# Turning x in the next step, between the turn of x1 and picks 3 and 4

## What was changed

`turn_x(s)` stood behind chunk 2 of `layer1` in step s, ahead of `pick_first(s + 1)`; it now stands in step s + 1, behind `turn_x1(s)` and ahead of picks 3 and 4. `spread_x(s)`, which stood at the end of VectorE's step s, now stands in step s + 1 behind product 2 and the low part of chunk 1, ahead of product 3. The last step's turn and spread stand in the tail.

```diff
@@ tensor
                 fill(s, 0)
                 if s:
                     turn_x1(s - 1)
+                    turn_x(s - 1)
                 pe.wait_ge(first_ready, s + 1)
                 wait_free(s, 0)
                 pick(s, 3)
...
                 layer1(s, 2)
-                turn_x(s)
                 if s + 1 < STEPS:
                     wait_free(s, 3)
                     pick_first(s + 1)
...
             top_layers(6, 0)
             turn_x1(end)
+            turn_x(end)
             top_layers(6, 1)
             multiply_layers(end, 0)
@@ vector
                     multiply_fields(s, c)
                     if c:
                         take_low(s, c - 1)
-                spread_x(s)
+                    if s and c == SMALL_AT:
+                        spread_x(s - 1)
+            spread_x(STEPS - 1)
```

## The program it belongs to

```python
e = jnp.stack([tbl_0[ids[:, 0]], ..., tbl_38[ids[:, 38]]], axis=1)      # [1024, 39, 16]
X0 = Xi = e
for W in (W0, W1):                                                    # 39*39 -> 128, 39*128 -> 128
    z = jnp.einsum('bmd,bnd->bdmn', X0, Xi)
    z = z.reshape(z.shape[0], z.shape[1], M0 * Xi.shape[1])
    Xi = jnp.einsum('bdp,po->bod', z, W)
    res.append(Xi)
z = jnp.sum(jnp.concatenate(res, axis=1), axis=-1)                    # [1024, 256]
h = jnp.concatenate([z, dense_ctx], axis=1)
h = jnp.maximum(h @ W_top1 + b_top1, 0.0)
h = jnp.maximum(h @ W_top2 + b_top2, 0.0)
y = h @ W_top3
```

## Baseline

| | |
|---|---|
| time, median of 3 runs | 460.38 us (459.86 to 460.52) |
| the profiled execution: its time, its span | 459.01 us, 457.2 us |
| TensorE (PE), busy | 423.2 us (93%) |
| VectorE (DVE), busy | 324.5 us (71%) |
| ScalarE (ACT), busy | 231.1 us (51%) |
| GpSimd (POOL), busy | 304.5 us (67%) |
| chain that ended last | PE 80%, POOL 12%, issue 4% |

### Its profile

How to read it: one execution, slowest core, us unless ns; L and a number is a source line. 1 busy time by engine, 2 the same in 40 slices (tenths; PEclk the granted TensorE clock), 3 DMA queues, 4 the chain that set the end, 5 groups by cost and what they waited for, 6 DMA issues and landing times.

```text
span 457.2 us, 7147 instructions
## 1 busy us (share of the span) xinstructions
PE 423.2 (93%) x2536; PEld 287.2 (63%) x2536; DVE 324.5 (71%) x524; ACT 231.1 (51%) x460; POOL 304.5 (67%) x324
## 2 busy tenths in 40 slices
PE   4358778899999999999999999999999999999997
PEld 1025444566677666766676766666676676766796
DVE  2577878688876888688876888588877878588400
ACT  1325544455565556455565556455564556455423
POOL 5777777777777777777777777777777777730000
PEclk9768999799999999999999999999999999999999
DMA  7221222200000000000000000000000000000000
GB/s 202 64 55 31 55 55 54 53 8 6 8 7 9 8 6 6 8 8 8 8 6 8 8 6 8 7 8 8 7 8 7 8 8 6 6 5 2 0 1 2
DMA packets 17811, 8.92 MB, mean 20 GB/s; under 512 B 6568, under 2 KB 16944, under 8 KB 17776
## 3 DMA queue, kind: packets, MB, share of 16 engines
q0 software_dynamic: 10240, 2.58, 6.5%
q1 hardware_dynamic: 7536, 5.88, 4.7%
HBM read 8.43 MB, written 0.00 MB: 18 GB/s over the span
## 4 chain that ended last, share of the span: by engine, by line
PE 80%; POOL 12%; issue 4%; ACT 1%; DMA 1%; DVE 0%; POOLq 0%
PE l_ps L412 17%; POOL emb L324 12%; PE x_ps L366 11%; PE prod_ps L396 9%; PE x_ps L361 8%; PE z_ps L338 7%; PE x_ps L362 6%; PE x_ps L363 6%; PE x_ps L373 3%; PE l_ps L438 3%; PE prod_ps L382 2%; PE l_ps L433 2%; PE z_ps L333 2%; PE x_ps L357 1%; ACT x L565 1%
## 5 line engine op out<-in xcount | busy, mean ns | idle before, releaser
L324 POOL DMA_INDIRECT emb<-in_tables,rows_at x320 | 304.3, 951 | 99.8 <-issue 97.2
L692 DVE TENSOR_TENSOR z_ps<-z_ps,first 128x512 f32<-128x512 f32 x160 | 108.6, 697 | 69.8 <-PE z_ps L338 61.7
L704 DVE TENSOR_TENSOR low<-z_ps,high 128x512 fp32r<-128x512 f32 x128 | 87.9, 686 | 5.6 <-ACT high L559 2.4
L559 ACT CAST high<-z_ps 128x512 fp32r<-128x512 f32 x128 | 74.5, 587 | 34.3 <-DVE z_ps L692 34.0
L412 PEld LDWEIGHTS l_ps<-prod,w_sb 128*128 128x128 f32 x624 | 76.3, 191 | 22.3 <-issue 22.0
L412 PE MATMUL l_ps<-prod,w_sb 128*128 128x128 f32 x624 | 84.8, 282 | 0.0
L366 PE MATMUL x_ps<-products,ws_a 128*128 128x512 f32 x128 | 65.9, 598 | 0.0
L361 PE MATMUL x_ps<-high,ws_h 128*128 128x512 f32 x128 | 61.8, 483 | 0.0
L580 ACT COPY prod<-prod_ps 128x640 f32<-128x640 f32 x64 | 44.4, 694 | 32.5 <-PE prod_ps L396 32.5
L396 PE MATMUL prod_ps<-xb,x1t 64*128 64x160 f32 x512 | 52.4, 323 | 5.5 <-ACT prod L580 3.9
L338 PE MATMUL z_ps<-x,select 64*128 64x512 bf16 (+1 forms) x224 | 50.7, 393 | 6.2 <-DVE small L699 3.7
(11 more groups left out here) (61 smaller groups left out, 393.2 us busy)
## 6 DMA issues: line engine op xcount, KB each, us to landing
emb<-in_tables,rows_at POOLq DMA_INDIRECT x320, 2.3
w_sb<-in_w SPq DMA_DIRECT2D x3, 640.0 KB, 4.8
weights<-in_wt SPq DMA_DIRECT2D x2, 512.0 KB, 3.9
w_sb<-in_w SPq DMA_DIRECT2D x1, 576.0 KB, 4.4
select_f<-in_select SPq DMA_DIRECT2D x1, 512.0 KB, 3.4
ws_a<-in_w0a SPq DMA_DIRECT2D x1, 448.0 KB, 4.5
ws_b<-in_w0b SPq DMA_DIRECT2D x1, 448.0 KB, 6.6
dense_f<-in_dense SPq DMA_DIRECT2D x1, 384.0 KB, 7.1
```

Source lines behind the costliest of these rows:

```text
L324: pool.indirect_dma_start(emb[0:rows, s % EMBS, j, :], None, tables, bass.IndirectOffsetOnAxis(ap=rows_at[0:rows, s, j:j + 1].bitcast(U32) ...
L559: nc.scalar.copy(by_batch(high[:, i % len(SPLIT), :]), product(c)).then_inc(split_high, 1)
L692: nc.vector.tensor_tensor(to, product(c), by_batch(first[:, s % 2, :]), ALU.mult).then_inc(made, 1)
L704: nc.vector.tensor_tensor(by_batch(low[:, i % len(SPLIT), :]), product(c), by_batch(high[:, i % len(SPLIT), :]), ALU.subtract).then_inc(sp ...
```

## Forecast, written ahead of the run

From about step 5 TensorE, 93% busy, was taken to bound the kernel. 20 x 0.36 + 6 x 0.45 + 0.3 = 10.2 us of loss, less 1.2 us absorbed, gave 469.4 us, range 463.5 to 473.

## On the chip

New time over old: 1.0206, so slower.

| | before | after |
|---|---|---|
| time, median | 460.12 us (459.24 to 460.52, 4 runs) | 469.76 us (467.88 to 471.13, 4 runs) |
| ratio, with its 95% interval | | 1.0206 (1.0173 to 1.0239) |
| the profiled execution: its time, its span | 459.01 us, 457.2 us | 467.88 us, 466.0 us |
| PE busy, DVE busy | 423.2 us, 324.5 us | 422.2 us, 321.9 us |
| chain that ended last | PE 80%, POOL 12% | PE 57%, DVE 30%, POOL 4% |

The change made the kernel slower. No engine has more to do: both traces have 7147 instructions. The chain that ended last, in the page of the kernel after, tells where the time is: 30% of the span now leads through VectorE, which had no share worth naming before.

The account below looks back on a forecast made before the run.

Parts of the forecast that it names:

- Any delay of product 3 beyond about 0.5 us stalls TensorE: VectorE works without a gap from product 3 (257.92) to the next parts' turn (ends 263.32); TensorE's first pick follows at 263.90.
- VectorE's idle 1.44 us isn't used: VectorE's wait until pick 3 lands stays unfilled, since the turn of x stands behind that of x1.
- Product 3 comes 0.87 us later: In VectorE's step: turn at 257.50, spread from about 257.98 to 258.79, only then product 3, 0.87 us later.
- 0.36 us more in each of 20 steps: Steps holding layer 2: next parts turned at 264.19, first pick at about 264.26 rather than 263.90.
- About 0.45 us of new wait: Six top-block steps, picks 5 and 6: small's low part comes 0.87 us later, against 0.37 us for the moved turn.
- The early steps lose nothing, the end may lose 0.3 us: Early steps go by the gathers and lose nothing; the kernel's end may lose 0.3 us to the spread.
- 1.2 us absorbed by other waits: Deduction from the summed loss of 10.2 us, for what other waits in the kernel absorb.
- The way to the other side: Cheaper turn of x behind x1's, first pick 0.37 us earlier: 0.1 to 0.2 us saved in 26 steps, 457 us; faster 0.07.

## Review

### Why the prediction was right

The kernel got slower, 460.1 to 469.8 us, by the mechanism that was forecast and at nearly the forecast time (469.4 us). The main cause: the moved turn of x keeps VectorE idle for 1.49 us, and then 0.8 us of spreading stands in front of product 3, so product 3 and everything that VectorE does without a gap behind it, up to the turn of the next parts, comes 0.76 us later (6.91 us after the first pick rather than 6.15). TensorE's first pick waits for that turn: a layer 2 step takes 12.45 us rather than 12.13. With an extra VectorE tile that delayed product 3 by 0.72 us in the kernel before, and nothing moved, the step took 12.40 us and the kernel 471.7 us. With the turn of x put back and the spread alone left at its new place, the kernel took 460.0 us; with x turned ahead of x1, so that the spread ended before product 3 could start, it took 460.1 us.

Point by point:

- "Any delay of product 3 beyond about 0.5 us stalls TensorE": right, with 0.43 us for 0.5. Before, the turn of the parts ended 0.58 us ahead of the first pick; where TensorE waits for it, the pick starts 0.15 us behind its end, so 0.43 us are free. Four delays bear it out in layer 2 steps: 0.40 us (an extra tile half as large) cost nothing (12.12 and 12.15 us), 0.51 us (the turns exchanged, so that pick 3 and with it product 3 came later) cost 0.07, 0.72 us (the full extra tile) cost 0.27, 0.76 us (the change) cost 0.32.
- "VectorE's idle 1.44 us isn't used": right. The trace after has 1.49 us of it, now ended by the turn of x and no longer by pick 3. With the turn put back, the spread ran in that time and the kernel took 460.0 us.
- "Product 3 comes 0.87 us later": 0.76 us. The term took the spread's whole 0.81 us; the next product starts 0.73 us after the spread does, before the spread's row ends, and the spread itself started 0.03 us earlier than forecast (6.18 us after the first pick for 6.21). The Trainium skill, "VectorE: DVE Perf Modes", section "The DRAIN you can't avoid", says that the next operation waits until the pipeline is empty but that one that isn't held starts earlier; of these two the traces show the second here, an overlap of 0.08 to 0.09 us.
- "0.36 us more in each of 20 steps": 0.31 to 0.36 us. The smaller delay (less 0.11 us) and the smaller slack (0.07 us) nearly cancel.
- "About 0.45 us of new wait" in each of the six steps with a top block (0.87 for small's low part less 0.37 for the moved turn is 0.50): the wait came, but the step grew by only 0.27 us. From the first pick to pick 5's weight load it is 8.22 us rather than 7.48 (281.01 to 289.23, before 276.04 to 283.52): 0.26 us for the turn, 0.48 us of wait. From there to the next first pick it is 5.12 us rather than 5.59 (to 294.35, before to 289.11), 0.47 us less without the turn. The term that was mis-sized is the price of the turn: it was booked at 0.37 us at both places, but it cost 0.47 us at the old one and 0.26 us at the new one (the time from the weight load of picks 3 and 4, or of the turn ahead of them, to the next weight load grew from 257.50 to 257.82, 0.32 us, to 261.80 to 262.38, 0.58 us). These 0.21 us lower the net loss of a top step and buy nothing in layer 2 steps, since those go by VectorE.
- "The early steps lose nothing, the end may lose 0.3 us": 0.1 and 0.4 us.
- "1.2 us absorbed by other waits": no such thing showed. The terms as measured (averages of the steps) give 20 x 0.33 + 6 x 0.28 + 0.5 = 8.8 us, the difference of the profiled spans. The sum of the prediction, 10.2 us, was too high by the sizes above, mostly in the top steps, and the deduction happened to make up for that: that the forecast came so near is in this part luck.
- The way to the other side was half there: the turn is indeed cheaper in its new place, by 0.21 us. But VectorE's chain held the first pick. With the turns exchanged it held it less, and the time came back to that of before and not below it; but that run didn't have the cheaper place, since the turn of x, now ahead of the turn of x1, cost TensorE 0.50 us (pick 3 started 6.23 us after the first pick rather than 5.73).

What stays open: whether the early part of a step could use TensorE's 0.21 us if product 3 came no later than before; no run tried that. The medians differ by 0.8 us more than the spans of the profiled executions. The other three executions of the changed kernel took 469.0 to 471.1 us, and only the one at 467.9 has a trace, so where they spent the rest isn't shown. Nor do the mean granted clocks settle it: they were 0.956 to 0.971 there, but 0.971 both in the traced execution and in the one at 469.0 us.

### What to carry to other kernels

An engine that is 71% busy can be one delay away from setting the pace: look for the longest stretch that it works without a gap, ahead of something that the busiest engine waits for, and measure how much later that stretch could start (here 0.43 us). Idle time is only worth filling with work whose input is there when the idle time begins; the same 0.8 us of work was free at this place with its input ready, and cost 0.3 us in each step when the input came late. When work is moved, ask for every wait of the old place and of the new one which event ends it.

### What was not expected of the hardware

- The four fp32 turns of x (40x40) cost TensorE 0.47 us between chunk 2 and the first pick, and 0.26 us ahead of picks 3 and 4. In the trace after, the weight load of a pick stands among those of the turns:

```profile
274.25 0.20 PEld L382 LDWEIGHTS prod_ps<-eye,first 40*128 40x128 f32 x2 [0.17 <-issue]
...
274.34 0.09 PEld L338 LDWEIGHTS z_ps<-x,select 64*128 64x128 bf16 x1
...
274.37 0.20 PEld L382 LDWEIGHTS prod_ps<-eye,first 40*128 40x128 f32 x2
```

  The turns use rows 0 to 39 of the array and pick 4 rows 64 to 127, so they may run side by side; that is argued from the rows and was not measured by itself. It fits that the turns of x cost 0.50 us when the turns of x1, which use all 128 rows, stood between them and the picks.
- VectorE's 128x624 tile has a row of 0.81 us, but a following product of 128x512 starts 0.72 to 0.73 us after it; behind 128x312 (row of 0.48 us) it starts after 0.40 us.
